# Quads of W_fc on GpSimd's queue, and a new order of loads, roots and scales in an eight-core layer kernel

**Profile.** One profiled execution on the slowest core, in us unless ns is written; L12 is line 12 of the kernel. 1 busy time (PEld: TensorE's weight loads), 2 busy tenths in 40 slices (PEclk: granted clock), 3 DMA queues, 4 the chain that ended last, 5 costly groups with the idle time before them and its releaser, 6 DMA issues.

```text
span 682.2 us, 8815 instructions; the slowest of 8 cores (672.5 to 682.2 us)
## 1 busy us (share of the span) xinstructions
PE 622.4 (91%) x2857; PEld 281.5 (41%) x2914; DVE 337.9 (50%) x365; ACT 283.8 (42%) x353; POOL 186.6 (27%) x225
## 2 busy tenths in 40 slices
PE   1998897898888995999999999999999999999995
PEld 0343343344333442444444444444444444444442
DVE  0649997937699965777673302333412222000232
ACT  1355653367798744943056620016660003441000
POOL 5414335154210000401443272334330224000130
PEclk9998998999799995999999999999999999999998
DMA  8999999767647999156633411125200221000111
GB/s 116 168 255 304 237 245 353 261 204 244 245 182 251 334 272 315 67 155 216 215 123 100 144 67 62 62 93 179 100 32 1 93 92 62 1 0 1 62 61 62
DMA packets 20498, 102.99 MB, mean 151 GB/s; under 512 B 2659, under 2 KB 2787, under 8 KB 17510
## 3 DMA queue, kind: packets, MB, share of 16 engines
q1 hardware_dynamic: 18582, 91.94, 39.5%
q0 software_dynamic: 1872, 10.49, 9.5%
HBM read 91.93 MB, written 20.97 MB: 166 GB/s over the span
## 4 chain that ended last, share of the span: by engine, by line
PE 66%; DMA 20%; issue 5%; DVE 5%; POOL 2%; ACT 1%; DVEq 0%; SPq 0%; POOLq 0%; ACTq 0%
PE pO L797 30%; PE pF L776 26%; DMA gbc<-gam 6%; DMA xr<-xTt 4%; DMA rawp<-wpjP 3%; DMA rawq<-wfcQ 3%; DMA aspill<-lnr 2%; DVE samax L1099 2%; PE pF L754 2%; PE pF L797 2%; DVE wfc L1144 2%; PE pF L711 2%; DMA lnr<-xtok 1%; PE pF L687 1%; PE pF L725 1%
## 5 line engine op out<-in xcount | busy, mean ns | idle before, releaser
L776 PE MATMUL pF<-ybuf,wfc 128*128 128x512 bf16 x1002 | 228.0, 382 | 1.2
L797 PE MATMUL pO<-wpj,G 128*128 128x512 bf16 x942 | 218.7, 381 | 2.1 <-DVE lnr L1209 1.2
L979 ACT ACTIVATE G<-pF,sv,sscal 128x512 bf16<-128x512 f32 x128 | 99.3, 776 | 207.3 <-PE pF L776 204.2
L776 PEld LDWEIGHTS pF<-ybuf,wfc 128*128 128x128 bf16 x1024 | 100.6, 99 | 121.3 <-issue 3.6
L797 PEld LDWEIGHTS pO<-wpj,G 128*128 128x128 bf16 x960 | 94.0, 98 | 114.8 <-issue 3.3
L1209 DVE SCALAR_TENSOR_TENSOR lnr<-pO,sscal,lnr 128x1024 f32<-128x1024 f32 x13 | 16.7, 1283 | 180.0 <-PE pO L797 170.0
L687 PE MATMUL pF<-xr,win 128*128 128x512 bf16 x314 | 73.9, 395 | 21.3 <-DMA xr<-xTt 16.4
L687 PEld LDWEIGHTS pF<-xr,win 128*128 128x128 bf16 x320 | 31.9, 101 | 62.8 <-issue 29.1
L597 POOL TENSOR_SCALAR lnr<-lnr,rs,nb 128x1024 f32<-128x1024 f32 x14 | 16.7, 1195 | 101.2 <-DMA lnr<-aspill 64.8
L1144 DVE SCALAR_TENSOR_TENSOR wfc<-rawq,pO 128x1024 bf16<-128x1024 f32 x32 | 38.6, 1216 | 9.1 <-PE pO L745 8.5
L1085 DVE TENSOR_TENSOR_SCAN srb<-decay,carry,ub 128x512 f32<-128x512 f32 x32 | 40.0, 1274 | 5.5 <-ACT ub L914 2.7
(11 more groups left out here) (104 smaller groups left out, 521.8 us busy)
## 6 DMA issues: line engine op xcount, KB each, us to landing
rawp<-wpjP SPq DMA_DIRECT2D x9, 2048.0 KB, 14.1
rawq<-wfcQ SPq DMA_DIRECT2D x8, 2048.0 KB, 31.4
rre<-wpjP SPq DMA_DIRECT2D x16, 512.0 KB, 11.6
lnr<-xtok SPq DMA_DIRECT2D x14, 512.0 KB, 4.3
aspill<-lnr SPq DMA_DIRECT2D x14, 512.0 KB, 4.8
lnr<-aspill SPq DMA_DIRECT2D x14, 512.0 KB, 3.2
yout<-lnr SPq DMA_DIRECT2D x13, 512.0 KB, 2.6
xr<-xTt POOLq DMA_DIRECT2D x5, 1024.0 KB, 18.7
```

Of the source, the lines that this page charges most:

```text
L776: mm = t.matmul(fb(n), qdst(q)[:, k, 128 * m:128 * m + 128], ybuf[tt][:, k, :], start=(k == 0), stop=(k == NCH - 1))
L797: return t.matmul(pR(b)[:, 512 * h:512 * h + 512], G[:, gslot(m), 128 * (b % 4):128 * (b % 4) + 128], pdst(m)[:, 512 * h:512 * h + 512], s ...
L979: s.activation(G[:, p, :], fb(n), AF.Gelu, bias=col(C_BFC, m), scale=sscal[:, 1:2]).then_inc(f_free, 1)
```

**Old kernel.**

| | us |
|---|---|
| median of 3 runs (lowest, highest) | 683.16 (682.26, 683.75) |
| profiled execution, its own time | 683.7 |
| span of its slowest core, core 2 | 682.2 |
| shortest span (core 3) | 672.5 |
| TensorE busy on core 2, matmuls | 622.4 (91%) |
| VectorE busy | 337.9 (50%) |
| ScalarE busy | 283.8 (42%) |
| GpSimd busy | 186.6 (27%) |

**Computes.**

```python
# x: (2, 8192, 1024); per channel scan, projection, layer norm, residual, layer norm
h = x @ W_in.T + b_in
s = s * decay + B_p * h_t;  y_t = C_p * s            # over the tokens
out = y @ W_out.T + b_out
x = layernorm(x + layernorm(out) * gamma + beta)
# FFN with fake-quantised weights: one scale for a whole matrix
def fake_quant_weight(w):
    scale = max(abs(w)) / 127
    return clip(round(w / scale), -128, 127) * scale
h = gelu(x @ fq(W_fc).T + b_fc + 2 * lora_fc(x))     # W_fc: 4096 x 1024
h = h @ fq(W_proj).T + b_proj + 2 * lora_proj(h)     # W_proj: 1024 x 4096
x = layernorm(x + h)
```

**Patch.** SyncE's list: the load of raw quad 5 now follows x of blocks 0 and 1, beta and gamma, and the wait for TensorE's 24th group follows it; raw quads 6 and 7 are issued by GpSimd, after its wait for TensorE's 40th group and before its last three carries; x of block 2 and then x of block 3 move up; octs 5, 6 and 7 of W_proj stand ahead of the re-reads 12 to 16, and the loads of spilled blocks 0 and 1 behind re-read 22. GpSimd takes the root of a block before it adds the next block's beta. VectorE computes the scale of W_fc between the two halves of layer norm 2.

```diff
@@ SyncE
                 load_q(3)
-                load_q(5)
-                q.wait_ge(f_full, 24)
                 q.wait_ge(c_bsp, 1)
                 load_x(0)
                 load_x(1)
                 q.dma_start(out=bbc[:], in_=bet.broadcast_to([128, D])).then_inc(d_gb, 16)
                 q.dma_start(out=gbc[:], in_=gam.broadcast_to([128, D])).then_inc(d_gb, 16)
+                load_q(5)
+                q.wait_ge(f_full, 24)
                 load_q(4)
-                q.wait_ge(f_full, WG)
-                load_q(6)
-                load_q(7)
                 spill_o(8)
...
                 spill(0)
+                load_x(2)
                 spill_o(10)
-                load_x(2)
                 spill_o(11)
                 spill(1)
+                load_x(3)
                 load_x(4)
-                load_x(3)
                 load_x(5)
...
                 load_p(4)
+                load_p(5)
+                load_p(6)
+                load_p(7)
 
                 q.wait_ge(l_add, NHALF)
                 load_again(12)
                 load_again(13)
-                load_p(5)
-                load_p(6)
                 load_again(14)
                 q.wait_ge(l_xb, NHALF)
                 load_again(15)
                 q.wait_ge(t_full, NHALF)
                 load_again(16)
-                load_p(7)
+
+                q.wait_ge(k_free, 32)
+                q.wait_ge(d_p[2], 16)
+                q.dma_start(out=rawp[2][:].rearrange("p c n -> p (c n)"), in_=wpjP[2]).then_inc(d_p[2], 16)
+                for i in range(17, 21):
+                    load_again(i)
+                q.wait_ge(s_la, 4)
+                load_again(21)
+                load_again(22)
                 q.wait_ge(d_sp[0], 16 * 3)
                 q.wait_ge(l_zb, NHALF)
                 load_a(0)
                 q.wait_ge(d_sp[1], 16 * 3)
                 load_a(1)
-                for i in range(17, 21):
-                    load_again(i)
-
-                q.wait_ge(k_free, 32)
-                q.wait_ge(d_p[2], 16)
-                q.dma_start(out=rawp[2][:].rearrange("p c n -> p (c n)"), in_=wpjP[2]).then_inc(d_p[2], 16)
-                q.wait_ge(s_la, 4)
-                load_again(21)
-                load_again(22)
@@ GpSimd
-                for n in range(16, WG):
+                for n in range(16, WG - 3):
+                    keep(n)
+
+                g.wait_ge(f_full, WG)
+                for n in (6, 7):
+                    g.dma_start(out=rawq[n][:], in_=wfcQ[n]).then_inc(d_q[n], 16)
+                for n in range(WG - 3, WG):
                     keep(n)
...
                 add_beta(0)
+                rstd1(0)
                 add_beta(1)
-                rstd1(0)
-
-                g.wait_ge(s_scan, WG)
+                rstd2(0)
+
                 g.memset(la[:], 0.0).then_inc(c_la, 1)
-                rstd2(0)
                 rstd1(1)
                 add_beta(2)
                 rstd2(1)
-                rstd1(2)
-                add_beta(3)
-                rstd2(2)
-                add_beta(4)
-                rstd1(3)
-                add_beta(5)
...
+                for b in range(2, NDIR):
+                    rstd1(b)
+                    if b > 2:
+                        rstd2(b - 1)
+                    if b + 1 < NDIR:
+                        add_beta(b + 1)
+                rstd2(NDIR - 1)
+                for b in range(NDIR, NHALF):
+                    add_beta(b)
                     rstd1(b)
                     rstd2(b)
@@ VectorE
                 amax_all(0)
-                ln(2)
+                ln_stat1(2)
+                ln_gamma(2)
                 scales(0)
+                ln_add(2)
                 ln(3)
```

**Effect.** The edit hardly moved the run time (-0.26%).

| | before | after |
|---|---|---|
| median of 20 runs each, us | 683.13 | 681.21 |
| ratio after to before, 95% interval | | 0.9974 (0.9963 to 0.9985) |
| profiled execution, span of its slowest core, us | 682.2 (core 2) | 679.6 (core 1) |
| mean span of the eight cores there, us | 676.8 | 676.6 |
| VectorE's wait for raw quad 5, mean of cores, us | 1.0 | 14.0 |

A forecast was written before the change was run, and what follows sets the result against it. It took the first layer norms' hand-offs, 105 to 163 us, and the wait for W_proj's last oct as bounds: 683.2 + 1.5 - 6 = 678.7 us. It predicted 678.5 us, between 673 and 685 us.

The forecast's parts named there:

- The octs: Last oct of W_proj, moved ahead of 2.5 MB of re-reads, lands before VectorE wants it: 6 us off TensorE's wait.
- the early part: First layer norms, 105 to 163 us: stall some 11 us, some 6 us given back, folds about 1.5 us late.
- The waits for roots: VectorE's waits for GpSimd's roots in the first layer norms: much of 15.6 us may go, giving back some 6 us.
- Quad 5's place: Quad 5 queues behind 2 MB of x, beta and gamma, landing at about 108 us: VectorE stalls some 11 us.

**Why the prediction named the right terms and got their sum wrong.**

- **The octs: right in kind, sized too low.** The forecast took 6 us off TensorE's wait by loading the last octs of W_proj (2 MB each) ahead of the re-reads. No core waits for an oct after the change (before: 4.75 us on the mean of the cores, 6.4 on the slowest). With the octs alone moved in the kernel before, the ratio was 0.9859 (0.9821 to 0.9896), some 9.6 us. Part of what goes beyond the wait is TensorE's clock behind it, as the sum below shows; the rest is not taken apart.
- **The step that failed: the price of the early part.** The forecast had quad 5 land at 108 us, a stall of some 11 us, the first layer norm 7.5 us late, 6 us given back by shorter waits and the folds of W_fc 1.5 us late. It gave no price to the second queue: quads 6 and 7 stood in it only as "with quad 6 beside it". Measured on the mean of the cores: a stall of 14.0 us, quad 5's maximum at 110.7 us, the first statistics 13.8 us late, the end of the first layer norm 10.1 us late, the folds 5.2 us late (166.8 instead of 161.6 us). The waits for roots did shorten, from 13.4 to 1.3 us, twice what the forecast hoped for, but a new wait of 3.7 us for a W_out product came in.
- **The main cause: raw quads 6 and 7 in GpSimd's queue.** VectorE wants them only at 134 us. Issued at 97 us in a second queue, they take part of full DMA engines (share 1.00, 325 GB/s from 97 to 121 us) from what is wanted at once. With only them put back in SyncE's queue, the changed kernel took 675.5 us, ratio 0.9895 (0.9866 to 0.9924) where the whole change has 0.9974 (0.9963 to 0.9985). Quad 5 then came 4.2 us sooner and the folds 4.6 us sooner, at 162.2 us, within 1 us of the kernel before; from quad 5's maximum to the first fold it is 56 us in both kernels. Moved alone in the kernel before, quads 6 and 7 made it slower, 1.0101 (1.0062 to 1.0141), with gamma the late one, by 11.65 us on the slowest core. The page "DMA: Bandwidth & Descriptors" of the Trainium skill says, under "Queues, rings and completion order", that each DMA engine takes turns between the queues it has work for. The traces agree: quad 5, issued over 40 us ahead of quads 6 and 7, landed some 16 us ahead of them when all stood in SyncE's queue, and 8 us ahead when they stood in GpSimd's.
- **Quad 5's place: seen, but not the lever.** The forecast put the stall down to the 2 MB of x, beta and gamma ahead of quad 5. For that alone its 11 us are right: with only quad 5 moved in the kernel before, VectorE waited 11.1 us for it (mean of the cores) and the ratio was 1.007 (1.0043 to 1.0097). But put back alone in the changed kernel it gave only 0.9968 (0.9947 to 0.9989): the stall went over to gamma (11.0 us on the mean, 14.5 on the slowest core). With quads 6 and 7 back as well, its place made no gain (0.9923, 0.9893 to 0.9952, against 0.9895), since VectorE then waited 8.1 us for TensorE, whose W_out products waited 6.1 us for ScalarE.
- **Sum on the mean of the cores.** Folds of W_fc +5.2, wait for the oct -4.75, the stretch between the first fold and the last maximum, without that wait, +1.9 us (89.3 to 91.2), a term that the forecast put at nothing: the last maximum comes 2.3 us later. TensorE, no longer idle ahead of it, makes the last eight W_fc products at full clock, so the first fold of W_proj is 1.5 us later instead of 2.3. From there to the last fold of W_proj it is 57.0 us before and 55.2 after; in the first 20 us of this stretch TensorE's granted clock is 0.87 before and 0.98 after (with quads 6 and 7 back 0.99, and 55.0 us). So the mean span ends 0.2 us shorter: what the early part lost, the octs and the clock behind them gave back.
- **Why the time is shorter by more than the mean.** The time is that of the slowest core. Before, the cores' first folds of W_proj lay between 256.6 and 266.6 us, after between 260.0 and 264.8; in the two profiles the largest span fell from 682.2 to 679.6. The forecast summed along the slowest core's trace alone and did not see that its late oct was partly that core's own: the cores waited 2.3 to 6.9 us for it. That the time came out inside the forecast's 673 to 685 us is in part luck: the early part was worse than priced, the stretch of folds longer, and the octs worth more.
- **Left open.** The stretch of folds is 90.0 to 91.2 us in the four kernels with GpSimd's new order, the new order of x and the scale moved, and 88.9 to 89.3 us (without the octs' wait) in the kernel before and in those with the octs, quad 5 or quads 6 and 7 moved alone. In the changed kernel VectorE waits 1.05 us there for a root that now stands behind a beta. Which of these parts costs was not tried alone. Nor do the runs tell whether the change with quads 6 and 7 back (0.9895) falls short of the octs alone (0.9859): the intervals overlap, and they come from two chips. The moves do not add up either: the three alone (0.9859, 1.007, 1.0101) multiply to 1.003, and the whole, with the other parts, is 0.9974.

**What to carry to other kernels.**

Here the DMA engines were full, and a second queue added no bandwidth (325 GB/s with it, 349 without): it only let data wanted late overtake data wanted early. In such a stretch, try the transfers in one queue in the order in which they are wanted, and look at when the consumer first touches each. A stall that moves from one operand to another when one load is moved back points at what shares the engines with both. And where the slowest core sets the time, read a wait on every core before pricing it.

**What the runs showed of the hardware that was not expected.**

TensorE's idle time for the last maximum cost more than itself. In the kernel before, core 2, the eight products after it ran at a granted clock of 0.50 (1.2 GHz); in the changed kernel, core 1, where TensorE was busy until then, at full clock (2.4 GHz). The chain of waits, before and then after (start, length, what):

```profile
261.00 3.43 PE pF L776 x8
```
```profile
260.94 1.74 PE pF L773 x8
```

and the table by stretch of the kernel before (columns as above), ahead of the products and during them:

```profile
254.00:261.00 7.00, 0.96 (x5) 0.40 (x4) 4.65 (x3) 0.78 (x1) 0.00 (x0) 0.84 1.01 326
261.00:265.00 4.00, 3.41 (x8) 0.88 (x6) 2.17 (x6) 0.49 (x1) 0.00 (x0) 0.50 1.02 205
```

A wait of 6.0 us was followed by 1.7 us lost in slow products. The low clock went on into the folds of W_proj, as the next stretch shows, before and then after:

```profile
265.00:270.00 5.00, 3.48 (x8) 1.08 (x9) 2.07 (x4) 5.00 (x6) 0.00 (x0) 0.50 0.95 342
```
```profile
265.00:270.00 5.00, 4.22 (x13) 1.58 (x14) 2.92 (x5) 5.00 (x5) 0.00 (x0) 0.66 0.94 325
```

Over the eight kernels, the higher the granted clock in the first 20 us of these folds (0.87 in the kernel before, 0.98 in the changed one, 1.00 with quad 5 alone put back; means of the cores), the shorter the whole stretch of folds: 57.0, 55.2 and 54.8 us. So removing the wait is worth more than the wait.
